# A decoder layer on eight cores: the split of the key weight and context moved into the lead-in

**Profiler page.** One profiled execution on the slowest core, in us unless ns is written; L12 is line 12 of the kernel. 1 busy time (PEld: TensorE's weight loads), 2 busy tenths in 40 slices (PEclk: granted clock), 3 DMA queues, 4 the chain that ended last, 5 costly groups with the idle time before them and its releaser, 6 DMA issues.

```text
span 168.6 us, 3111 instructions; the slowest of 8 cores (166.1 to 168.6 us)
## 1 busy us (share of the span) xinstructions
PE 137.5 (82%) x830; PEld 104.2 (62%) x830; DVE 109.3 (65%) x209; ACT 91.7 (54%) x251; POOL 85.7 (51%) x93
## 2 busy tenths in 40 slices
PE   0199878989783693999999999979996888999960
PEld 0199867869562592873678778514355635889860
DVE  0007836798979998979389990267998454445462
ACT  1114567999999757559655050025768744145521
POOL 7904008979999888989879780202456000000000
PEclk9999999999999789699999999999999999999997
DMA  4999930788907990000000000099999940000001
GB/s 107 208 323 328 293 41 8 257 241 285 268 14 218 269 381 11 0 0 0 4 0 0 0 4 0 7 333 305 325 242 300 354 166 2 4 0 0 0 0 62
DMA packets 7072, 22.58 MB, mean 134 GB/s; under 512 B 3296, under 2 KB 3824, under 8 KB 6032
## 3 DMA queue, kind: packets, MB, share of 16 engines
q1 hardware_dynamic: 5440, 11.28, 23.5%
q0 software_dynamic: 864, 11.01, 20.4%
q10 hardware_dynamic: 752, 0.10, 0.4%
HBM read 22.12 MB, written 0.27 MB: 133 GB/s over the span
## 4 chain that ended last, share of the span: by engine, by line
PE 48%; DVE 15%; issue 13%; ACT 12%; POOL 4%; DMA 4%; DVEq 1%; ACTq 0%; SPq 0%; POOLq 0%
PE bank L1303 7%; PE bank L1061 7%; PE bank L973 5%; PE bank L1035 5%; PE bank L1074 4%; DMA win<-in_w_in 4%; DVE state L741 4%; ACT decay L509 3%; PE bank L1118 3%; PE bank L1326 3%; POOL eq L420 2%; DVE xs L677 1%; PE bank L1109 1%; PE bank L1206 1%; PE bank L1107 1%
## 5 line engine op out<-in xcount | busy, mean ns | idle before, releaser
L509 ACT ACTIVATE decay<-dt,neg_a 128x126 f32<-128x126 f32 x128 | 39.2, 389 | 9.1 <-DVE state L741 9.1
L378 POOL TENSOR_TENSOR prod<-state,c_all 128x512 f32<-128x512 f32 x31 | 40.6, 1325 | 3.9 <-DVE state L741 2.8
L741 DVE TENSOR_TENSOR_SCAN state<-decay,bank 128x512 f32<-128x512 f32 x32 | 37.9, 1208 | 4.6 <-PE bank L1035 4.3
L1061 PE MATMUL bank<-prod,ident 128*128 128x128 f32 x160 | 22.2, 289 | 0.5 <-POOL prod L385 0.5
L1061 PEld LDWEIGHTS bank<-prod,ident 128*128 128x128 f32 x160 | 21.1, 204 | 1.8 <-issue 1.5
L1035 PE MATMUL bank<-diag_hi,du_t 128*128 128x512 f32 x32 | 17.2, 538 | 5.0 <-DVE state L741 4.6
L973 PE MATMUL bank<-xt,win 128*128 128x128 f32 x64 | 10.1, 329 | 7.8 <-DMA win<-in_w_in 7.8
L385 POOL TENSOR_TENSOR prod<-prod 128x512 f32<-128x512 f32 x12 | 15.6, 1296 | 1.7
L677 DVE SCALAR_TENSOR_TENSOR xs<-bank,cw,xs 128x126 f32<-128x126 f32 (+2 forms) x24 | 6.8, 340 | 13.9 <-ACT xs L448 13.5
L973 PEld LDWEIGHTS bank<-xt,win 128*128 128x128 f32 x64 | 9.7, 242 | 7.8 <-issue 7.8
L1035 PE MATMUL bank<-diag_lo,du_t 128*128 128x512 f32 x32 | 12.9, 402 | 0.0
(11 more groups left out here) (165 smaller groups left out, 286.9 us busy)
## 6 DMA issues: line engine op xcount, KB each, us to landing
win<-in_w_in SPq DMA_DIRECT2D x8, 512.0 KB, 12.4
gw<-in_gate_w POOLq DMA_DIRECT2D x2, 1792.0 KB, 12.0
uw<-in_up_w POOLq DMA_DIRECT2D x2, 1792.0 KB, 13.3
dw<-in_down_w POOLq DMA_DIRECT2D x2, 1792.0 KB, 20.4
wout<-in_w_out SPq DMA_DIRECT2D x1, 2048.0 KB, 14.4
c_all<-c_rows SPq DMA_DIRECT2D x1, 1024.0 KB, 6.8
gs_bc<-in_gate_s SPq DMA_DIRECT2D x1, 896.0 KB, 16.0
c<-in_ctx SPq DMA_DIRECT2D x4, 128.0 KB, 8.5
```

What stands on the lines that cost most here:

```text
L378: pool.tensor_tensor(prod[:, q % PRING, :, b * L:(b + 1) * L], state[:, u % SRING, :, :], c_all[:, h * GH:(h + 1) * GH, b * L:(b + 1) * L] ...
L509: ins = act.activation(decay[:, q % DRING, :, n, 1:L], dt[:, d, :].rearrange("p (b l) -> p b l", b=BC)[:, :, 1:L], ACT.Exp, scale=neg_a[:, ...
L741: dve.tensor_tensor_scan(state[:, u % SRING, :, :].rearrange("p n l -> p (n l)"), decay[:, q % DRING, b, :, :].rearrange("p n l -> p (n l) ...
L1061: mm = pe.matmul(to, ident[:, :], prod[:, q % PRING, n, :], start=False, stop=(h == NH - 1 and n == left - 1))
```

**Timings so far.**

| what | value |
|---|---|
| time, median of 3 runs | 170.44 us (170.44 to 171.22) |
| profiled execution, its own time | 170.12 us |
| its span on the slowest core (of 8: 166.1 to 168.6) | 168.6 us |
| granted TensorE clock, mean of each core | 0.969 to 0.998 |
| busy: TensorE | 137.5 us (82%) |
| busy: VectorE | 109.3 us (65%) |
| busy: ScalarE | 91.7 us (54%) |
| busy: GpSimd | 85.7 us (51%) |
| last chain, by engine | TensorE 48%, VectorE 15%, issue 13%, ScalarE 12%, GpSimd 4%, DMA 4% |

**Task.**

```python
# x (16, 64, 512), ctx (16, 64, 512), float32
# 1. state-space block (Mamba style)
proj = x @ W_in.T;  u, gate = proj[..., :1024], proj[..., 1024:]
u = silu(conv4(u) + conv_b)                       # four taps along the tokens
ts, Bm, Cm = rms-normalised parts of u @ W_x.T    # 32, 16, 16 columns
dt = softplus(ts @ W_dt.T + b_dt);  A = -exp(A_log)
state = state * exp(dt * A) + (dt * u) * Bm       # scan over the 64 tokens, 1024 x 16 states
y = (sum_n state * Cm + u * D) * silu(gate)
x = layernorm(x + y @ W_out.T)
# 2. linear cross attention, 8 heads of 64, over channels
q, k, v = Wq x, Wk ctx, Wv ctx
q = softmax(q, over the head's channels) / 8;  k = softmax(k, over positions)
out = Wo ((k v^T) q) + bo, scaled to unit norm, times g and sqrt(64)
x = layernorm(x + out)
# 3. gated feed-forward, 512 -> 1792 -> 512, integer weights with scales
x = layernorm(x + down(silu(gate(x)) * up(x)))
```

**Change tried.**

- The loads of the key weight and of both contexts are issued right after the fifth input weight tile (win4) instead of after the gate projection; their buffers get memory of their own.
- The split leaves the loop but for the second context. ScalarE rounds the key weight in the lead-in between two Silus, and the contexts around the copies for B and C. GpSimd makes ones_r, the remainder of the key weight and that of the first context ahead of the diagonals; VectorE keeps the remainder of the second context at step 13 (it was at 15).
- KEY_STEP goes from 9 and 22 to 7 and 20: all key work is two steps sooner.
- The value product runs at step 8 on TensorE, and its copy right behind the gates at step 7 on ScalarE.
- The TensorE part of "turn" is a step sooner, ScalarE's "soft" a step later and behind the key work.
- After the loop, the third query tile goes ahead of the second sequence's "mat", and ScalarE takes inverse_norm(0) and inverse_norm(1) later.

```diff
--- before.py
+++ after.py
@@ -52,16 +52,16 @@
 ATT = ["ucat"] + [f"{n}.{j}" for j in range(BC) for n in KEY_USES]
 
 
-LATE_KEYS = [(BC - 1, "ctx"), (BC - 1, "mat")]
-READY_STEP, KEY_STEP = {0: 8, 1: 13}, {0: 9, 1: 22}
+KEYS_ELSEWHERE = [(0, "ready"), (BC - 1, "ctx"), (BC - 1, "mat")]
+READY_STEP, KEY_STEP = {1: 13}, {0: 7, 1: 20}
 KEY_PLAN = {
-    "act": [("ready", 0, 0), ("pos", 0, 8), ("pos", 1, 8), ("pos", 2, 9), ("pos", 3, 9), ("ctx", 0, 12)],
-    "dve": [("ready", 0, 2), ("key", 0, 3), ("key", 1, 3), ("key", 2, 5), ("key", 3, 5), ("mat", 0, 14), ("mat", 1, 14)],
+    "act": [("pos", 0, 8), ("pos", 1, 8), ("pos", 2, 9), ("pos", 3, 9), ("ctx", 0, 12)],
+    "dve": [("ready", 0, 0), ("key", 0, 3), ("key", 1, 3), ("key", 2, 5), ("key", 3, 5), ("mat", 0, 14), ("mat", 1, 14)],
     "pool": [("pos", 0, 6)],
     "pe": [("key", 0, 2), ("key", 1, 2), ("key", 2, 4), ("key", 3, 4), ("pos", 0, 7), ("pos", 1, 7), ("pos", 2, 8),
            ("pos", 3, 8), ("ctx", 0, 10), ("ctx", 1, 10), ("ctx", 2, 11), ("ctx", 3, 11), ("mat", 0, 13), ("mat", 1, 13)]}
 
-PREP = {"pe": {"dt": (-11, 0), "turn": (-6, 2)}, "act": {"soft": (-10, 0), "turn": (-6, 3)},
+PREP = {"pe": {"dt": (-11, 0), "turn": (-7, 2)}, "act": {"soft": (-9, 0), "turn": (-6, 3)},
         "dve": {"soft": (-10, 1), "du": (-8, 2), "low": (-5, 4)}}
 DT_PARTS = [(0, 1), (1, 1)] + [(2 * p, 2) for p in range(1, PAIRS)]
 DT_CHUNKS = [first for first, _ in DT_PARTS] + [DC]
@@ -73,7 +73,8 @@
 
 def key_work(engine, step):
     return [(name, j, c) for j in range(BC) for name, c, after in KEY_PLAN[engine]
-            if (READY_STEP if name == "ready" else KEY_STEP)[j] + after == step and (j, name) not in LATE_KEYS]
+            if (j, name) not in KEYS_ELSEWHERE
+            and (READY_STEP if name == "ready" else KEY_STEP)[j] + after == step]
 
 
 def prep_work(engine, step):
@@ -129,13 +130,9 @@
         win_mem.close()
         late_mem = whole.enter_context(ExitStack())
         state = sb("state", [P, SRING, GH, L], F32, late_mem)
-        wk_raw, wk_hi, wk_lo = (sb("wk_raw", [P, H], F32, late_mem), sb("wk_hi", [P, H], F32R, late_mem),
-                                sb("wk_lo", [P, H], F32R, late_mem))
-        c2 = [sb(f"c2{j}", [P, H], F32, late_mem) for j in range(BC)]
-        cs = [sb(f"cs{j}", [P, H], F32R, late_mem) for j in range(BC)]
         kdiag, gt = sb("kdiag", [P, KC, P], F32R, late_mem), sb("gt", [P, H], F32, late_mem)
         wq_rows = sb("wq_rows", [P, H], F32, late_mem)
-        sb("win_rest", [P, KC * 2 * DI - 10 * H - SRING * GH * L])
+        sb("win_rest", [P, KC * 2 * DI - 3 * H - SRING * GH * L])
 
 
         scan_mem = whole.enter_context(ExitStack())
@@ -162,6 +159,9 @@
         km, nkm, rz = lb("km", [P, KC]), lb("nkm", [P, KC]), lb("rz", [P, 4])
 
         ek = lb("ek", [P, KC, H])
+        wk_raw, wk_hi, wk_lo = lb("wk_raw", [P, H]), lb("wk_hi", [P, H], F32R), lb("wk_lo", [P, H], F32R)
+        c2 = [lb(f"c2{j}", [P, H]) for j in range(BC)]
+        cs = [lb(f"cs{j}", [P, H], F32R) for j in range(BC)]
         scan_mem.close()
 
         xq, eq = sb("xq", [P, QRING, H]), sb("eq", [P, 2, H])
@@ -270,6 +270,12 @@
             load("wdt", wdt[0:RK, :], w_dt)
             for p in range(PAIRS, 2 * PAIRS):
                 load(f"win{p}", win[:, p, :, :], w_in[p])
+                if p == PAIRS:
+                    for r in range(2):
+                        load("wk", wk_raw[64 * r:64 * r + 64, :], wk)
+                    for j in range(BC):
+                        for r in range(2):
+                            load(f"ctx{j}", c2[j][64 * r:64 * r + 64, :], ctx[j])
             load("wv", wv_sb[:, :, :], wv)
             sp.wait_ge(const_done, 1)
             for c in range(KC):
@@ -287,11 +293,6 @@
                 load("gain", g8[64 * r:64 * r + 64, :], gain)
 
             sp.wait_ge(gate_full, 2)
-            for r in range(2):
-                load("wk", wk_raw[64 * r:64 * r + 64, :], wk)
-            for j in range(BC):
-                for r in range(2):
-                    load(f"ctx{j}", c2[j][64 * r:64 * r + 64, :], ctx[j])
             for j in range(BC):
                 load("wq", wq_rows[64 * j:64 * j + 64, :], wq)
 
@@ -353,6 +354,15 @@
                     pool.dma_start(dst[:, rows, :], src[:, rows, :]).then_inc(landed[name], 16)
 
 
+            pool.tensor_copy(ones_r[:, :], ones[:, :]).then_inc(ones_r_done, 1)
+            pool.wait_ge(wk_hi_done, 1)
+            pool.tensor_tensor(wk_lo[:, :], wk_raw[:, :], wk_hi[:, :].bitcast(F32), ALU.subtract).then_inc(wk_lo_done, 1)
+            pool.wait_ge(cs_hi, 1)
+            pool.wait_ge(wk_lo_done, 1)
+            pool.tensor_tensor(cs[0][64:P, :], c2[0][64:P, :], cs[0][64:P, :].bitcast(F32),
+                               ALU.subtract).then_inc(cs_lo, 1)
+            pool.wait_ge(cs_lo, 1)
+
             def diagonals(h, b):
                 some = slice(h * GH, (h + 1) * GH)
                 for part, diag, ready in ((b_hi, diag_hi, b_hi_done), (b_lo, diag_lo, b_lo_done)):
@@ -454,11 +464,20 @@
                 act.wait_ge(conv_step, (TAPS - 1) * (first + n))
                 act.activation(xs[:, first:first + n, :], xs[:, first:first + n, :], ACT.Silu).then_inc(xs_done, 1)
 
+            def key_weight_high():
+                need(act, "wk")
+                act.activation(wk_hi[:, :], wk_raw[:, :], ACT.Copy).then_inc(wk_hi_done, 1)
+
+            def context_high(j):
+                need(act, f"ctx{j}")
+                act.activation(cs[j][:, :], c2[j][:, :], ACT.Copy).then_inc(cs_hi, 1)
+
             need(act, "cw", "cb")
             tap0(0)
             for e in range(1, len(CONV_PARTS)):
                 tap0(e)
                 silu(e - 1)
+            key_weight_high()
             silu(len(CONV_PARTS) - 1)
             act.preload_act_table_set(LOG_EXP)
             need(act, "a")
@@ -471,12 +490,14 @@
             act.activation(rms[:, 1:3], rms[:, 1:3], ACT.Ln, bias=eps_rms[:, :], scale=1.0 / NS).then_inc(rms_log, 1)
             act.wait_ge(rms_log, 1)
             act.activation(rms[:, :], rms[:, :], ACT.Exp, scale=-0.5).then_inc(rms_root, 1)
+            context_high(0)
             act.wait_ge(tst_full, 1)
             act.activation(tst[0:RK, :], prep_ps[0:RK, 0:P], ACT.Copy).then_inc(tst_done, 1)
             act.wait_ge(c_t_full, 1)
             act.activation(c_t[:, :], drive_ps[0][0:NS, 0:P], ACT.Copy).then_inc(c_t_done, 1)
             act.wait_ge(c_t_done, 1)
             act.dma_start(c_rows, c_t[:, :]).then_inc(c_row, 16)
+            context_high(1)
 
             def softplus_log(e):
 
@@ -527,13 +548,6 @@
                                ACT.Copy).then_inc(free, 1)
 
             def keys(name, j, c):
-                if name == "ready":
-                    if j == 0:
-                        act.activation(ones_r[:, :], ones[:, :], ACT.Copy).then_inc(ones_r_done, 1)
-                        need(act, "wk")
-                        act.activation(wk_hi[:, :], wk_raw[:, :], ACT.Copy).then_inc(wk_hi_done, 1)
-                    need(act, f"ctx{j}")
-                    act.activation(cs[j][:, :], c2[j][:, :], ACT.Copy).then_inc(cs_hi, 1)
                 if name == "pos":
                     held, free = att_filled(act, f"pos{c}.{j}")
                     if j > 0 and c == 0:
@@ -558,16 +572,16 @@
                 if s + 2 * BC < UNITS:
                     decays(s + 2 * BC)
                 for name, p in prep_work("act", s):
+                    if name == "turn":
+                        du_by_token(p)
+                for name, j, c in key_work("act", s):
+                    keys(name, j, c)
+                for name, p in prep_work("act", s):
                     if name == "soft":
                         softplus_log(p)
-                    if name == "turn":
-                        du_by_token(p)
                 if s == GATES:
                     gates()
-                if s == GATED + 1:
                     copy_ucat()
-                for name, j, c in key_work("act", s):
-                    keys(name, j, c)
 
             inverse_root(rstd[:, :], mv[:, 1:2], eps_ln[:, :], 0)
             keys("ctx", BC - 1, 0)
@@ -614,17 +628,16 @@
                     attention_out(0)
                 if t == 9:
                     attention_out(1)
-                if t == 10:
-                    inverse_norm(1)
                 if t >= 4:
                     queries_by_channel(t - 4)
                 if t < TILES:
                     exp_queries(t)
                 if 1 <= t <= 2:
                     late_mat(t - 1)
-                if t == 8:
+                if t == 9:
                     inverse_norm(0)
             attention_out(2)
+            inverse_norm(1)
             inverse_norm(2)
             attention_out(3)
             inverse_norm(3)
@@ -761,10 +774,7 @@
 
             def keys(name, j, c):
                 if name == "ready":
-                    if j == 0:
-                        dve.wait_ge(wk_hi_done, 1)
```

(7 more changed lines are left out.)

**Outcome.** The edit saved 2.9% of the run time.

The changed kernel takes 166.03 us (median of 4 runs, 164.60 to 166.49) against 170.72 us before: ratio 0.9714, 95% interval 0.9677 to 0.9752, so 4.9 us faster. The profiled execution took 166.49 us.

A forecast was written before the change was run, and what follows sets the result against it. The prediction took the scan loop to set the time, with GpSimd pacing the changed part and TensorE the limit from 80 us: 170.4 - 2.5 + 0.8 + 0.1 - 1.0 = 167.8 us, between 165.8 and 170.3.

The forecast's parts named there:

- the split as what holds the loop: Scan loop: the split on VectorE stops the scans for 5.9 us; removal and key work in TensorE's idle time gain 2.5 us.
- TensorE's backlog: TensorE, the limit from 80 us: key work put in its earlier 5.5 us idle shortens the backlog by up to 2 to 3 us.
- GpSimd as the pace: Loop from 49.4 us: GpSimd, busy 13.45 of 15.5 us, paces this part; only about 2 us of idle can be won.
- The value product at step 8: TensorE at step 8: waits about 2 us for the first gate, next drive behind it; counted as a loss of 0.8 us.
- The lead-in: Before the scans: idle time of VectorE and GpSimd takes the split, six more loads delay gate weights; a loss of 0.1 us.
- The attention: Attention: third query tile sooner removes VectorE's 0.88 us wait, later inverse norms let the last transposed tiles through; gain 1.0 us.

**Why the prediction was right in direction and range and wrong in its largest step.**

The forecast was 167.8 us (165.8 to 170.3), faster; measured were 166.03 us, ratio 0.9714 (0.9677 to 0.9752). The direction held, and the range narrowly. The gain was forecast at 2.6 us and is 4.9 us. That the range held owes something to luck, as two errors of opposite sign partly cancel: for the loop and the end of it without the value product 2.5 us were forecast, and the stages shrank by 6.5 us with that product put back (loop 67.48 to 62.91 us, drain 9.51 to 7.55 us), while the value product was counted at a loss of 0.8 us and cost 0.9 to 1.9 us.

In what follows the loop is the time from the first scan to VectorE's last state products, and the drain the time from there to the first norm, in which TensorE works off what is left in its list; both are medians of eight cores in one profiled execution. "Turn" transposes a pair of chunks of dt times u on TensorE, and ScalarE and VectorE copy it out; "soft" is ScalarE's logarithm and what goes with it for a later chunk's dt.

**Main cause of the outcome.** Of the 4.9 us, 1.0 us is the attention's. The rest was made by the new order of TensorE's and ScalarE's lists in the loop; the load taken off VectorE gave none by itself (with the split moved and nothing else the ratio was 1.0039, 1.0005 to 1.0073). Two moves carry it. (1) Turn a step sooner on TensorE and soft behind the key work on ScalarE: with these alone put back, the loop took 67.49 us in place of 64.82, which is the 67.48 us of the kernel before; VectorE then waited 2.67 us, on all eight cores, for a transposed chunk pair that stood behind the context products, against at most 0.39 us in the changed kernel. The times of that kernel, 167.17 and 165.97 us, are too few to show it. Two other kernels do: with the value product at its old step in both, the one without this move and with the old order after the loop had the ratio 0.9935 (0.9901 to 0.9968) and the one with both moves 0.9661 (0.9604 to 0.9718), about 4.7 us, of which the order after the loop has 1.1 us. (2) The key work two steps sooner: with it alone put back, the kernel took 168.04 us (ratio 0.9852, 0.9814 to 0.9890), the loop 66.32 us and the drain 9.13 us in place of 7.56. The two depend on each other: with the split and the keys moved and nothing else, the loop was as long as before (67.88 us). Whether the new order needs the split moved is not shown, as the new order was not run without it.

**The step that failed: the split as what holds the loop.** The prediction read a gap of 5.9 us in the scans, filled by the split on VectorE, and counted 2.5 us for its removal and for key work put in TensorE's idle time there. With the split moved and all else as before, the kernel was not faster (ratio 1.0039, 1.0005 to 1.0073). The scans did start 5.0 us sooner behind the gap, at scan 11 counted from 0, but their lead was 2.7 us at scan 18 and gone at scan 20: VectorE had waited 2.6 us for one transposed chunk pair and 2.3 us for the next, and on five of the eight cores 1.1 to 1.7 us for a drive. In the changed kernel the gap itself remains on the slowest core, 5.8 us, now as a wait of 4.62 us for the first key product. A gap in an engine's row is not its price: the lead has to be followed to the next place where the engines meet. What the prediction said of TensorE's backlog was sound: the drain fell by 1.95 us (9.51 to 7.56 us).

**The term that was missing: turn and soft.** They were in the diff and were given no price. By the loops of the profiled executions they are worth 2.7 us, the largest single item, and 5.0 us where the value product is at its old step (67.88 to 62.91 us). The trace before showed the wait in front of that transposed chunk pair as only 0.6 to 1.2 us. With the split alone moved it was 2.3 us, and 2.67 us with the keys moved too. That it grew because the scans came to it sooner is argued from these three, and the two halves, turn and soft, were not run apart.

**GpSimd as the pace: right for the stretch, wrong for the loop.** The prediction capped the gain by GpSimd's idle time from 49.4 to 64.9 us, about 2 us. In that stretch the cap held: by the median of eight cores GpSimd was busy 13.4 us before, 14.4 after and 14.9 with the value product put back. But the loop as a whole shrank by 2.7 us, and by 4.6 us with that product put back. Near saturation in one stretch was no bound for the loop, as GpSimd had idle time further on (12.3 us busy of 15 between 80 and 95 us before, 13.2 after, medians).

**The value product at step 8: right in kind, too small.** It was counted as a loss of 0.8 us, for TensorE's wait for the gates. The wait was as forecast, 1.75 to 2.02 us on the eight cores. What the prediction did not have is the clock: on six cores the granted clock averaged 0.57 to 0.79 from 46 to 54 us, part of that time at 1.2 GHz in place of 2.4 (core 1: 28 matmuls at 0.60). With the product back at step 9 core 1 showed 1.00 there and 47 matmuls, the loop took 62.91 us in place of 64.82, and the kernel 164.58 us (ratio 0.9661, 0.9604 to 0.9718; this interval overlaps that of the changed kernel). The loss is 1.9 us by the loop's length and about 0.9 us by the ratios of the times, and the lead-in of that profiled execution was 0.8 us longer (24.31 against 23.47), which is most of the difference; the size stays open between the two. An estimate of its parts: on the two cores whose clock did not fall in that stretch, the loop took 63.87 and 63.55 us, some 0.8 us above the 62.91, and on the six others the median was 64.94 us, another 1.2 us. So the wait would be near what was forecast and the clock the rest. Against the kernel before, the low clock is no new loss, it comes sooner: there TensorE waited 2.36 to 3.60 us for the first key product at about 54 us, the clock fell during it or within 2 us of its end on seven of eight cores (core 5 stayed at 1.00), and over 36 to 70 us the median granted clock was 0.90 before and after, and 0.95 with the product put back. The Trainium skill, page "TensorE: Matmul & The Clock Gate", section "HAM oscillation — how this bites in real kernels", says that waits for data can send TensorE back to its half clock, so that the work behind them starts slow; the trace of core 1 agrees, those of cores 0 and 6, at 1.00 behind waits of 1.75 and 1.82 us, show that a wait of this length may also pass without it.

**The lead-in: 0.1 us forecast, 0.5 us measured** (22.95 to 23.47 us). One part is seen: GpSimd's remainder of the first context (1.26 us) ends after b_hi, the rounded part of B, is ready, and the first diagonal starts 0.55 to 0.72 us behind b_hi on the eight cores where it was 0.33 us. The experiments' lead-ins spread from 23.4 to 24.3 us with the same early loads, so the rest can't be told from the scatter of the transfers.

**The attention: right.** Forecast were 1.0 us, measured 1.0 (29.48 to 28.48 us from the first to the second norm); with that order alone put back the stage took 29.61 us and VectorE's 0.88 us wait at the third query tile returned.

**What to carry to other kernels.**

When work is taken off an engine's list in a pipelined loop, follow the lead step by step, scan by scan, to the next join; here 5.0 us were won at one unit and given back nine units later, where a transposition stood behind key work on TensorE. Here the work that the recurrence waits for (the transposed chunk and the exponents that free a bank) paid when it stood ahead of side work in the lists, and moving the side work paid fully only together with that. A product placed where it must wait for another engine can cost more than the hidden share of the wait suggests, if TensorE's clock is low behind it: a loss of 0.8 us was forecast, and 0.9 to 1.9 us were measured. And one profiled execution is one sample: the kernel with turn and soft put back lost all of the loop's gain in its profiled execution, and in another its median core was as fast as the changed kernel's.

**What the runs showed of the hardware that was not expected.**

- Behind a wait of 1.75 to 2.02 us on TensorE, in an otherwise busy loop, the granted clock of six of eight cores was 0.57 to 0.79 over 46 to 54 us and that of two stayed at 1.00; cores 0 and 3 both waited 1.75 us, and only core 3 fell (0.79). With the wait taken away core 1 ran 47 matmuls in that stretch in place of 28. In the kernel before, core 5 stayed at 1.00 behind a wait of 2.37 us, and core 4 was at 0.89 from 49.4 to 64.9 us, around one of 3.60 us.
- The 128x512 remainder of the key weight took 2.98 us on VectorE beside GpSimd's products before, and 1.26 us on GpSimd in the lead-in. The Trainium skill, page "SBUF — State Buffer", section "SBUF: two separate sides", says that a VectorE operation with two SBUF inputs and a GpSimd operation that reads SBUF hold a shared pair of ports one at a time, each for its whole length. The trace before agrees in kind: the two products next to the remainder, started at 50.78 us, took 2.51 us, and the remainder, started at 50.87 us, ended 0.56 us behind them. Beside the second remainder (53.88 us, 1.65 us long) it was GpSimd that was slower: its addition took 1.54 us and its product 1.73 us, where most of its products take 1.28 us.
